# Reordering the VectorE and ScalarE work around the scores of batch 1, with three smaller edits in a fused FFN and attention kernel

**Profiler page.** The page is one execution under the profiler, slowest core; times in us unless marked ns, Lnnn a source line. Parts: engine busy times, 40 slices in busy tenths (PEclk is TensorE's granted clock), DMA queues, the critical chain, the costliest instruction groups (busy, mean ns, idle before and its releaser), DMA issues.

```text
span 197.3 us, 2966 instructions
## 1 busy us (share of the span) xinstructions
PE 190.1 (96%) x1005; PEld 160.7 (81%) x1005; DVE 135.8 (69%) x309; ACT 95.9 (49%) x189; POOL 51.5 (26%) x58
## 2 busy tenths in 40 slices
PE   7899999999999999999989999999999999999994
PEld 2598888888888888888878877998888888888894
DVE  2848777997869967688999765988646642455522
ACT  3367454959516763666793656611443203443200
POOL 3269696000369920199200200002000000000000
DMA  5990000063000020133200232000131110000011
GB/s 160 359 317 33 0 0 2 0 219 132 0 0 0 3 53 0 17 62 61 54 0 0 41 62 35 0 3 2 27 53 28 35 48 27 0 0 3 0 53 53
DMA packets 19935, 9.57 MB, mean 49 GB/s; under 512 B 15952, under 2 KB 18384, under 8 KB 19664
## 3 DMA queue, kind: packets, MB, share of 16 engines
q1 hardware_dynamic: 19472, 8.99, 16.6%
q10 hardware_dynamic: 448, 0.39, 0.6%
HBM read 5.97 MB, written 1.05 MB: 36 GB/s over the span
## 4 chain that ended last, share of the span: by engine, by line
PE 91%; DVE 5%; DMA 1%; ACT 1%; issue 1%; DVEq 0%
PE ring L1072 56%; PE acc L1072 33%; DMA residual<-x_in 1%; PE acc L1112 1%; DVE qk_rows L913 1%; DVE bn L789 1%; DVE hidden_T L876 1%; DVE w_prod_split L1007 1%; PE acc L1120 1%; ACT w_prod_split L714 0%; DVE probs_T L1003 0%; DVE gated L870 0%; ACT qk_rows L637 0%; DVE residual L953 0%; DVE mean_var L792 0%
## 5 line engine op out<-in xcount | busy, mean ns | idle before, releaser
L1072 PE MATMUL ring<-normed_T,w_split 128*128 128x512 f32 (+1 forms) x408 | 89.9, 378 | 0.6 <-DVE normed_T L904 0.3
L1072 PEld LDWEIGHTS ring<-normed_T,w_split 128*128 128x128 f32 x408 | 72.8, 188 | 14.8 <-issue 1.2
L625 ACT ACTIVATE gated<-ring 128x512 f32<-128x512 f32 x40 | 23.8, 597 | 50.7 <-PE ring L1072 49.2
L1072 PE MATMUL acc<-w_split,hidden_T 128*128 128x512 f32 (+1 forms) x247 | 45.3, 333 | 0.0
L1072 PEld LDWEIGHTS acc<-w_split,hidden_T 128*128 128x128 f32 x247 | 38.4, 189 | 5.6 <-DVE w_split L997 0.4
L870 DVE TENSOR_TENSOR gated<-gated,ring 128x512 f32<-128x512 f32 x34 | 23.3, 686 | 27.8 <-PE ring L1072 27.6
L876 DVE TENSOR_TENSOR hidden_T<-gated,hidden_T 128x512 fp32r<-128x512 f32 x32 | 22.9, 717 | 1.5 <-ACT hidden_T L632 1.1
L632 ACT ACTIVATE hidden_T<-gated 128x512 fp32r<-128x512 f32 x32 | 20.1, 628 | 5.7 <-DVE gated L870 5.6
L1072 PE MATMUL ring<-normed_T,expand_split 128*128 128x512 f32 x96 | 22.6, 391 | 0.0
L1072 PEld LDWEIGHTS ring<-normed_T,expand_split 128*128 128x128 f32 x96 | 17.8, 188 | 3.7
L947 DVE TENSOR_TENSOR residual<-residual,acc 128x256 f32<-128x256 f32 x24 | 9.9, 412 | 12.8 <-PE acc L1072 12.7
(11 more groups left out here) (93 smaller groups left out, 196.9 us busy)
## 6 DMA issues: line engine op xcount, KB each, us to landing
raw<-w_in SPq DMA_DIRECT2D x7, 256.0 KB, 3.4
staged_blocks<-raw SPq DMA_DIRECT2D x32, 40.0 KB, 2.0
w_raw<-expand_in SPq DMA_DIRECT2D x1, 1152.0 KB, 5.0
w_raw<-w_in SPq DMA_DIRECT2D x1, 1024.0 KB, 6.5
out<-residual SPq DMA_DIRECT2D x8, 128.0 KB, 1.7
residual<-x_in SPq DMA_DIRECT2D x6, 128.0 KB, 6.1
w_raw<-proj_in SPq DMA_DIRECT2D x1, 512.0 KB, 6.3
normed<-normed SPq DMA_DIRECT2D x4, 128.0 KB, 2.2
```

The source lines that it names most:

```text
L625: nc.scalar.activation(gated[:, n % GATE_BUFS], ring_bank(s), ACT.Silu if s[0] == "up" else ACT.Gelu).then_inc(act_ready, 1)
L1072: return nc.tensor.matmul(out, stationary, moving, start=start, stop=stop)
```

**Timings so far.**

- median of three runs: 199.2 us (199.13 to 199.37)
- the profiled execution: 199.04 us, span 197.3 us
- TensorE busy: 190.1 us (96%)
- VectorE busy: 135.8 us (69%)
- ScalarE busy: 95.9 us (49%)
- GpSimd busy: 51.5 us (26%)

**Computes.**

```python
def ffn(x):            # H = 1024
    hidden = silu(x @ W1.T) * (x @ W3.T)
    return fwht(hidden) @ W2.T

def attention(x):      # QK = 32, expand_dim = 512, v_dim = 256
    h = layernorm(x) * ln_gamma + ln_beta
    query, key, linear, pre_gelu = split(h @ expand.T)
    geglu = linear * gelu(pre_gelu)
    local, value = geglu[..., :256], geglu[..., 256:]
    scores = query @ key.T / sqrt(32) + causal_mask_with_slope
    attn = softmax(scores) @ value
    return x + concat(local, attn) @ project.T

x = x + 0.5 * ffn(layernorm(x))
x = x + attention(layernorm(x))
x = x + 0.5 * ffn(layernorm(x))
```

**Change tried.** The list of steps around the first attention block is changed: for batch 0, `pt` 2 now comes after `out` 0 and `pt` 3 after the first two `score` steps of batch 1, where all four `pt` steps alternated with the `vw` steps. As `pt` of batch 0 has no part on TensorE, this moves work of VectorE and ScalarE only. `vw` 2 of batch 1 moves ahead of the first `up` step of the second FFN, on all engines. The split of `loc` 0 of batch 1 is put off until just before `out` 3; the split of `val` 1 of batch 1 is done before the gate of `loc` 1 and no longer behind it; the split of `loc` 1 is held through `vw` 2. The statistics of `out` 0 to 2 all stand behind the last score. The first products of the kernel run by halves of the split, high times high first, and wait for each half by itself. The last addition is done in two column halves, each sent out by a DMA of its own, one issued by SyncE and one by ScalarE.

```diff
--- before.py
+++ after.py
@@ -95,13 +95,13 @@
         loc, val, score, pt, vw = ([tiles(kind, 0, b, n) for b in range(B)] for kind, n in
                                    (("loc", KD), ("val", KD), ("score", NT), ("pt", NT), ("vw", NT)))
         return ([("qk", 0, 0, 0)] + down[:2] + score[0][:2] + down[2:3] + score[0][2:] + down[3:]
-                + loc[0] + t[1] + val[0] + [("qk", 0, 1, 0)] + loc[1][:1] + alternate(pt[0], vw[0])
-                + out[:2] + score[1][:2] + out[2:3] + score[1][2:] + out[3:] + val[1] + loc[1][1:] + t[0][:3]
-                + vw[1][:1] + t[0][3:] + vw[1][1:2])
+                + loc[0] + t[1] + val[0] + [("qk", 0, 1, 0)] + loc[1][:1] + alternate(pt[0][:2], vw[0])
+                + out[:1] + pt[0][2:3] + out[1:2] + score[1][:2] + pt[0][3:] + out[2:3] + score[1][2:] + out[3:]
+                + val[1] + loc[1][1:] + t[0][:3] + vw[1][:1] + t[0][3:] + vw[1][1:3])
 
     def second_ffn():
         up, t, down = [tiles("up", 1, b, NC) for b in range(B)], tiles("t", 2, 1), tiles("down", 1, 0)
-        return (up[0][:1] + tiles("vw", 0, 1)[2:] + tiles("pt", 0, 1) + up[0][1:2] + tiles("out", 0, 1) + up[0][2:]
+        return (up[0][:1] + tiles("vw", 0, 1)[3:] + tiles("pt", 0, 1) + up[0][1:2] + tiles("out", 0, 1) + up[0][2:]
                 + down[:2] + t + down[2:] + up[1] + tiles("down", 1, 1))
 
     return first_ffn() + attention() + second_ffn()
@@ -114,7 +114,7 @@
                     ("up", 0, 1, 4): (4,), ("up", 0, 1, 5): (5,), ("up", 0, 1, 6): (6,)}
 
 STATISTICS_AFTER = {("out", 0, 0, 0): (), ("out", 0, 0, 1): (), ("out", 0, 0, 2): (),
-                    ("score", 0, 1, 1): (("out", 0, 0, 0), ("out", 0, 0, 1)), ("score", 0, 1, 3): (("out", 0, 0, 2),)}
+                    ("score", 0, 1, 3): tiles("out", 0, 0, NT - 1)}
 TURNED_AFTER = {("qk", 0, 1, 0): ("pt", 0, 0), ("up", 1, 0, 0): ("pt", 0, 1), ("down", 1, 0, 0): ("t", 2, 1)}
 QK_ROWS_AFTER = {("down", 0, 1, 0): 0, ("vw", 0, 0, 1): 1}
 
@@ -125,7 +125,9 @@
     return following[0] in ("up", "loc", "val", "t", "had", "pt", "vw")
 
 
-HELD_THROUGH = alternate(tiles("pt", 0, 0), tiles("vw", 0, 0, NT - 1)) + tiles("t", 2, 0, NT - 1) + tiles("vw", 0, 1, 1)
+HELD_THROUGH = (tiles("pt", 0, 0) + tiles("vw", 0, 0) + tiles("out", 0, 0, NT - 1) + tiles("score", 0, 1)
+                + tiles("t", 2, 0) + tiles("vw", 0, 1, 2))
+SPLIT_BEFORE = (("loc", 0, 1, 1),)
 
 
 def numbered(kinds):
@@ -290,7 +292,7 @@
         both_var_ready, both_ready = sem("both_var_ready"), sem("both_ready")
         affine_even, affine_odd = sem("affine_even"), sem("affine_odd")
         xt_hi, xt_lo = sem("xt_hi"), sem("xt_lo")
-        x_done, x_half = sem("x_done"), sem("x_half")
+        x_done, x_half, last_half = sem("x_done"), sem("x_half"), sem("last_half")
         qk_full, qk_hi, qk_rows = sem("qk_full"), sem("qk_hi"), sem("qk_rows_ready")
         qk_copied = [sem("q_copied"), sem("k_copied")]
         logits_ready, exp_ready = sem("logits_ready"), sem("exp_ready")
@@ -486,9 +488,13 @@
             for b in range(B):
                 for t in range(NT):
 
+                    if ("down", 1, b, t) == LAST:
+                        sp.wait_ge(last_half, 1)
+                        sp.dma_start(out_d[b, t * P:(t + 1) * P, 0:P], X[:, b, t, 0:P]).then_inc(out_done, 16)
+                        continue
                     sp.wait_ge(x_done, NT * (4 + b) + t + 1)
                     sp.dma_start(out_d[b, t * P:(t + 1) * P, :], X[:, b, t]).then_inc(out_done, 16)
-            sp.wait_ge(out_done, 16 * B * NT)
+            sp.wait_ge(out_done, 16 * (B * NT + 1))
 
 
         @block.gpsimd
@@ -683,7 +689,7 @@
             pending = None
             for s in STEPS:
                 kind, f, b, i = s
-                if pending and not deferred(s):
+                if pending and s not in HELD_THROUGH and (s in SPLIT_BEFORE or not deferred(s)):
                     gate_high(pending)
                     pending = None
                 if kind in ("up", "loc", "val"):
@@ -743,6 +749,10 @@
                 if s == ("score", 0, 1, NT - 1):
                     exponentials(1)
 
+            b, t = LAST[2:]
+            act.wait_ge(x_done, SUMS[LAST] + 1)
+            act.dma_start(out_d[b, t * P:(t + 1) * P, P:D], X[:, b, t, P:D]).then_inc(out_done, 16)
+
 
         @block.vector
         def _(dve):
@@ -952,6 +962,10 @@
                     n = NT * b + t
                     nc.vector.scalar_tensor_tensor(X[:, b, t], acc_bank(s)[:, D:2 * D], soft[:, n, 2:3], X[:, b, t],
                                                    ALU.mult, ALU.add).then_inc(x_done, 1)
+                elif s == LAST:
+                    for half, done in enumerate((last_half, x_done)):
+                        c = slice(half * P, (half + 1) * P)
+                        nc.vector.tensor_tensor(X[:, b, t, c], X[:, b, t, c], acc_bank(s)[:, c], ALU.add).then_inc(done, 1)
                 else:
                     nc.vector.tensor_tensor(X[:, b, t], X[:, b, t], acc_bank(s)[:, 0:D], ALU.add).then_inc(x_done, 1)
 
@@ -1133,13 +1147,25 @@
                                 k == 0, k == KD - 1)
                 return ins
 
+            def first_columns(s, w, q):
+
+
+                for step, (h, m) in enumerate(((0, 0), (1, 0), (0, 1))):
+                    for k in range(KD):
+                        c = slice((w * KD + k) * P, (w * KD + k + 1) * P)
+                        if h:
+                            pe.wait_ge(w13_lo, w + 1)
+                        pe.wait_ge(*((xt_lo, k + 1) if m else (xt_hi, k + 1)))
+                        mm(ring_bank(s, w)[:, q], W13[:, s[3], h, c], XT[:, 0, m, k, q],
+                           (step, k) == (0, 0), (step, k) == (2, KD - 1))
+
             def first_chunks():
 
                 first, second = ("up", 0, 0, 0), ("up", 0, 0, 1)
                 early, late = slice(0, S // 2), slice(S // 2, S)
                 for w in range(2):
-                    pe.wait_ge(w13_lo, w + 1)
-                    up_columns(first, w, early)
+                    pe.wait_ge(w13_hi, w + 1)
+                    first_columns(first, w, early)
                 first_transposes(1)
                 pe.wait_ge(*w13_split(1))
                 pe.wait_ge(warm_done, 2)
```

**Predicted.** The prediction took TensorE to bound the kernel. Score order 0.0 to -0.2, value split and `vw` 2 -0.7, about 0.2 kept at the start and about 0 at the end summed to -0.9, thus 198.3 us, range 197.5 to 199.1.

**After the run.** Faster: a run takes 0.66% less time than it did.

The changed kernel takes 197.9 us, the median of six runs (197.66 to 198.06), against 199.16 us before (six runs, 198.81 to 199.37). The ratio is 0.9934, 95% interval 0.9922 to 0.9945: 1.26 us faster. The span of the profiled execution went from 197.3 to 196.3 us. In what follows the 95% interval of a ratio stands in brackets behind it.

The account below looks back on a forecast made before the run.

Parts of the forecast that it names:

- The new score order gives its 1.3 us back in a new wait of about 1.2 us.: Scores of batch 1: TensorE reaches `val` 1.3 us earlier, then `loc` 1 waits for the gate of `val` 0; 0.0 to -0.2.
- an early gate as the way to a faster time: At `loc` 1 of batch 1: if the gate of `val` 0 comes early enough, all four waits go, 197.2 us.
- the four waits: TensorE's waits where the change acts: 1.1, 0.4 and 0.3 us for VectorE, 0.2 us for a value product's low part.
- The value split and `vw` 2 take away 0.4 and 0.3 us, sum -0.7.: Split of `val` 1 ahead of `loc` 1's gate removes 0.4 us; `vw` 2 fills 0.3 us before the second FFN: -0.7.
- The first products start 0.27 us earlier, and 0.2 of it stays.: Kernel start: products no longer wait for the low part, begin behind the warm-up 0.27 us earlier; about 0.2 stays.
- The last addition in halves gives about 0.: Kernel end: one addition of 0.42 us becomes two of perhaps 0.28, each followed by half the transfer: about 0.
- The way to a slower time: Split behind the exponentials delays `out` 3, its statistics and `val` 0's gate by over 1 us; `loc` 1 waits: about 199.8 us.

**Why the prediction was right, and where its sizes were off.**

The main cause of the measured 1.26 us: the split of `val` 1 now runs ahead of the gate of `loc` 1, and `vw` 2 ahead of the second FFN, and with that two waits of TensorE are gone. These edits alone took the kernel from 199.14 to 198.06 us, -1.08. Which of the two gave how much was not measured. The last addition in halves gave -0.23 alone. The other two parts, the new order around the scores and the first products by halves, gave +0.08 each alone, with intervals that hold zero or touch it. The four add up to -1.15 us (0.08 - 1.08 + 0.08 - 0.23), against -1.26 measured.

The forecast was -0.9. That the sum came so near is in part luck: 0.2 us counted for the start, which is not there, makes up for half of the 0.38 us missing in the waits.

- *The new score order gives its 1.3 us back in a new wait of about 1.2 us.* Right. The wait measured 1.37 us, and the score order alone took 199.22 us against 199.14. Both sizes were somewhat larger than forecast: TensorE came 1.7 us earlier to the `val` steps, and the new wait cost 0.27 us beyond its label. The reason given was right too: VectorE has no gap worth naming up to its last statistics, so a new order among its tasks can't bring forward the gate that comes behind all of them. With the normalization put behind that gate the whole change took 196.07 us (kernel before in that series: 199.14); with the old score order beside that later normalization, 197.89 (199.28). The score order was thus worth about 1.7 us as soon as the gate came early, 1.66 in the traces, and nothing before. The forecast had named an early gate as the way to a faster time, 197.2 us. The change does not bring the gate forward; it took that further edit, and the time was then lower than forecast, in part because the forecast had counted the four waits by their labels.
- *The value split and `vw` 2 take away 0.4 and 0.3 us, sum -0.7.* The mechanism was right and the size too small: -1.08. The step that failed was to price a wait by its label. Products behind a stop take longer than in a stream: the 12 products after the 0.3 us wait took 2.97 us, and 2.75 us without a wait. From the transposes to the end of `vw` 3 the stretch became 1.12 us shorter, with labelled waits of 0.76 in it; 0.22 of the remaining 0.36 is this, and the rest was not taken apart.
- *The first products start 0.27 us earlier, and 0.2 of it stays.* Wrong. Counted from the first transposes they start 0.45 us earlier, but the next chunk then waits 0.28 us for the low part of its weights on VectorE, which no part of the edit brings forward. Alone the edit took 199.22 us against 199.14.
- *The last addition in halves gives about 0.* Slightly off: 199.05 us against 199.28. The two short additions took 0.48 us together, where the forecast took 0.28 each, and the halves land in 1.6 us where the whole tile took 1.7. By the trace that is worth 0.04 us, so the cause of most of the measured 0.23 stays open. The Trainium skill, "DMA: Bandwidth & Descriptors", section "Anatomy of one DMA — SWDGE (gpsimd) path", gives a fixed part of about 2.0 us for a DMA that GpSimd issues, whatever its size. The stores here are issued by SyncE and ScalarE. They agree in kind, with a smaller number: 1.7 us in all, of which half the bytes saved 0.1.
- *The way to a slower time, the held split that delays the gate of `val` 0 by over 1 us.* It did not happen: the gate started at 113.28 in the changed kernel and at 113.10 before, and that execution was 0.19 us late already when it came to this part. The high part of that split stands behind the exponentials on ScalarE, and was ready as VectorE came to it: written from 107.67 to 108.28 us, read from 108.44.

The Trainium skill, "Perfetto Trace Analysis", section "Optimization Strategy", advises to find the gaps on the engine that one optimizes for, and to see how what blocks it could start sooner or be done faster. TensorE is that engine here, with 96% of the span. The trace agrees that what blocks it counts, and shows that a gap alone does not tell its worth. The largest gap in the changed part, 1.1 us, was closed for no gain: there VectorE, 9.72 us busy of the 10 from 100 to 110 us, set the pace, and behind its statistics the reciprocal root on GpSimd, for which it waits 1.15 us. The two smaller gaps, with VectorE at 6.83 of the 10 from 110 to 120 us, gave 1.08.

**What to carry to other kernels.**

Before a wait is priced, ask what the waiting engine will need next from the engine that it waits for, and whether that comes sooner too. If the serving engine is busy without a gap up to there, the wait only moves. What then helps is to put the task with a waiting consumer ahead of tasks that have time, above all into a gap in which the serving engine itself waits for something; an order that gave nothing by itself may show its gain only then. A wait that does go away is worth its label and the slower restart behind it, here 0.22 to 0.27 us.

**What the runs showed of the hardware.**

- A stop of TensorE cost more than its label: 12 products of 128x512 took 2.97 to 3.02 us behind a stop and 2.75 us in a stream (there counted from the end of the product ahead), 0.22 to 0.27 us more, at a granted clock of 1.00 in both. In the stream from 107.01 us the first weight load starts 0.12 us ahead of its product; behind the stop both start at 114.01.
- Two VectorE additions of 128x128 into one tile, back to back, took 0.48 us together, where one of 128x256 took 0.42.
